# Two-layer attention and mixture-of-experts kernel: bf16 stacks of 96 rows become float32r half stacks of 48 rows, masks of 64 rows, and a rotation without the swap matmul

## The edit

- The parts are two of float32r instead of three of bf16. A stack has three products of parts (48 rows) instead of six (96). Two heads share a buffer: the even head lies in partitions 0 to 63, the odd one in 64 to 127, and the matmuls name the half of the array (`tile_position`).
- A row maximum's slot holds two heads with up to 512 keys each; wide rows are two items, joined by a small maximum at the end of a group. Narrow numerator slots place neighbouring heads in different PSUM banks.
- A mask is added by two matmuls of 64 rows (64 and 128 columns) in the head's own half.
- The weights' channels are permuted so that one unit of 128 rows holds the first halves of all heads and the next unit the second halves. The rotation then uses the other unit's tile: the swap matmul is gone. The items of a rotation move in the order of work.
- The residual is read into its own buffer ahead of the layer; the input goes to a temporary instead of a stack buffer. At the start and at the end of the program all first (second) projections run before the attention, where half of them ran beside it.
- A group's pair of stacks is read by 8 DMAs instead of 9 (plain and turned together: 16 instead of 18).

```diff
-PARTS = 3
-TERMS = [(0, 0), (1, 0), (2, 0), (0, 1), (1, 1), (0, 2)]
-STACK = len(TERMS) * HD
+PARTS = 2
+STACKS = [[(0, 2, 0), (0, 1, 32)], [(0, 1, 0), (0, 2, 16)]]
+ROWS = 3 * HD
+SIDE = 64
+MASK_COLUMNS = [[(0, SIDE), (0, P)], [(0, P), (SIDE, P)]]
...
-        plain = sb("plain", [P, 2, 2, GROUP * T], BF16)
-        turned = sb("turned", [P, 2, 2, GROUP * T], BF16)
+        plain = sb("plain", [P, 2, 2, PAIRS * T], F32R)
+        turned = sb("turned", [P, 2, 2, PAIRS * T], F32R)
...
-                    def swap(key):
-
-                        a, u, q = key[1:]
-                        wait_drained(pe, ("proj", a, u, q))
-                        slot = take(key)
-                        for half in range(2):
-                            cols = slice(half * HALF, (half + 1) * HALF)
-                            last = nc.tensor.matmul(slot[:, cols], perm_sb[:, a, :], qs[plan.swap[key] % 2][:, cols],
-                                                    start=True, stop=True)
-                        give(key, last)
...
                     def head(buf, par, side, j, rows_):
-                        return buf[0:rows_, par, side, j * T:(j + 1) * T]
+                        at = SIDE * (j % 2)
+                        return buf[at:at + rows_, par, side, j // 2 * T:(j // 2 + 1) * T]
+
+                    def scores(dst, j, lhs, rhs, stop=True):
+
+                        return nc.tensor.matmul(dst, lhs, rhs, start=True, stop=stop,
+                                                tile_position=(SIDE * (j % 2), 0))
+
+                    def mask(dst, j, kind_, piece):
+
+                        lo, hi = MASK_COLUMNS[kind_][piece]
+                        at = SIDE * (j % 2)
+                        return nc.tensor.matmul(dst[:, lo:hi], pick_sb[at:at + SIDE, piece, :],
+                                                mask_sb[at:at + SIDE, kind_, piece, lo:hi], start=False,
+                                                stop=hi - lo == P, tile_position=(at, 0))
...
                             slot = take(item)
+
+                            place = lambda k: k % 2 * HALF + k // 2 * (HALF // 2)
                             for k in range(heads):
                                 j = heads * part + k
-                                at = k * (2 * HALF // heads)
-                                dst = slot[:, at:at + w]
-                                last = nc.tensor.matmul(
-                                    dst, head(turned, g % 2, 1, j, rows_)[:, kb * P:(kb + 1) * P],
-                                    head(turned, g % 2, 0, j, rows_)[:, lo:lo + w], start=True, stop=not diagonal)
-                                if diagonal:
-                                    last = nc.tensor.matmul(dst[:, 0:P], idb[:], mask_sb[:, 0, :],
-                                                            start=False, stop=True)
+                                at = place(k)
+                                last = scores(slot[:, at:at + w], j,
+                                              head(turned, g % 2, 1, j, rows_)[:, kb * P:(kb + 1) * P],
+                                              head(turned, g % 2, 0, j, rows_)[:, lo:lo + w], stop=not masked)
+                                for piece in (0, 1) if masked and k % 2 else ():
+                                    for n in (k - 1, k):
+                                        last = mask(slot[:, place(n):place(n) + P], n, 0, piece)
                             give(item, last)
                         elif kind == "den":
                             g, j, qb = item[2:5]
                             slot = take(item)
                             for half in range(2):
                                 cols = slice(half * HALF, (half + 1) * HALF)
-                                last = nc.tensor.matmul(slot[:, cols], head(plain, g % 2, 0, j, STACK)[:, qb * P:(qb + 1) * P],
-                                                        head(plain, g % 2, 1, j, STACK)[:, cols], start=True, stop=True)
+                                last = scores(slot[:, cols], j, head(plain, g % 2, 0, j, ROWS)[:, qb * P:(qb + 1) * P],
+                                              head(plain, g % 2, 1, j, ROWS)[:, cols])
                             give(item, last)
...
-                            link(nc.vector.tensor_copy(parts[:, par, 0, :], src))
-                            link(nc.vector.tensor_tensor(rest[:], src, parts[:, par, 0, :], ALU.subtract))
-                        else:
-                            link(nc.vector.tensor_copy(parts[:, par, 1, :], rest[:]))
-                            nc.vector.tensor_tensor(parts[:, par, 2, :], rest[:], parts[:, par, 1, :],
-                                                    ALU.subtract).then_inc(split_done, 1)
-                            dve.wait_ge(split_done, job + 1)
+                        link(nc.vector.tensor_copy(parts[:, par, 0, :], src))
+                        nc.vector.tensor_tensor(parts[:, par, 1, :], src, parts[:, par, 0, :].bitcast(F32),
+                                                ALU.subtract).then_inc(split_done, 1)
...
-                            slot = filled(dve, key)
-                            nc.vector.tensor_tensor(rot, slot[:], table_sb[:, 1, :], ALU.mult).then_inc(drained(key), 1)
+                            link(nc.vector.tensor_tensor(rot, qs[(u ^ 1) % 2], table_sb[:, 1, :], ALU.mult))
...
-                            nc.vector.tensor_tensor(rot, rot, cosq, ALU.add).then_inc(rot_done, 1)
+                            nc.vector.tensor_tensor(rot, cosq, rot, ALU.add if u % 2 else ALU.subtract).then_inc(rot_done, 1)
...
-    blocks = ([(j, qb) for j in range(0, GROUP, 2) for qb in range(TT // 2)]
-              + [(j, qb) for j in range(GROUP) for qb in range(TT // 2, TT)])
+    blocks = [(pr, qb, c) for pr in range(PAIRS) for qb in range(TT) for c in range(1 + qb // (TT // 2))]
```

More of the change, by code:

```diff
@@ L25 @@
 GROUPS = HEADS // GROUP
-PARTS = 3
-TERMS = [(0, 0), (1, 0), (2, 0), (0, 1), (1, 1), (0, 2)]
-STACK = len(TERMS) * HD
+PARTS = 2
[3 more added lines that the diff above has]
+MASK_COLUMNS = [[(0, SIDE), (0, P)], [(0, P), (SIDE, P)]]
+PAIRS = GROUP // 2
+LOADS = 2 * sum(len(x) for x in STACKS)
 SCALE = 1.0 / 4.0
@@ L39 @@
 F32 = mybir.dt.float32
+F32R = mybir.dt.float32r
 I32 = mybir.dt.int32
@@ L66, in closes, with rotary @@
     return i == NSTEP - 1 or STEPS[i + 1][0] != STEPS[i][0]
-def project_first(q):
[L85 to L95, removed]
+def rotary(a, tensor, at, q):
+    u, v = 2 * tensor, 2 * tensor + 1
+    items = [(at, ("proj", a, u, q)), (at, ("cosine", a, u, q)), (at + 1, ("proj", a, v, q))]
+    if a == 0:
+        items += [(at + 1, ("split", a, u, 0, q)), (at + 2, ("parts", a, u, 0, q))]
+    items += [(at + 2, ("rotate", a, u, q)), (at + 2, ("cosine", a, v, q)), (at + 2, ("split", a, u, 1, q)),
+              (at + 3, ("parts", a, u, 1, q))]
+    if a == 0:
+        items += [(at + 3, ("split", a, v, 0, q)), (at + 3, ("parts", a, v, 0, q))]
+    return items + [(at + 3, ("rotate", a, v, q)), (at + 4, ("split", a, v, 1, q)), (at + 4, ("parts", a, v, 1, q))]
@@ L102, in project_second @@
[L102 to L110, removed]
@@ L114, in finish @@
+    return sorted(items + rotary(1, 0, 20, q) + rotary(1, 1, 27, q), key=lambda x: x[0])
 def finish(q):
@@ L191, in second_attention @@
     return attention(1, q, merged(beside, others))
[L194 to L199, removed]
 def items_of_start():
@@ L206, in items_of_start @@
     groups = [(0, ("group", 0, 1, 0)), (NSTEP, ("group", 0, 2, 0)), (2 * NSTEP, ("group", 0, 3, 0))]
-    before, later = parted(project_first(0))
-    return (alone(before) + [("group", 0, 0, 0)]
-            + attention(0, 0, merged(groups, later, [x for x in project_first(1) if x[1][0] not in ("v", "table")]))
+    return (alone(project_first(0)) + [("group", 0, 0, 0), ("residual", 0)]
+            + attention(0, 0, merged(groups, [(at + NSTEP + 2, x) for at, x in project_first(1) if x[0] not in ("v", "table")]))
             + alone(values) + [("group", 0, 0, 1)])
@@ L218, in items_of_loop, with diagonal @@
     return (attention(0, 1, merged(finish(-1), project_second(0), groups, maxima(0, 0, 3 * NSTEP + 3)))
-            + second_attention(0, merged(project_first(2), [(3 * NSTEP, ("group", 0, 0, 2))])))
+            + second_attention(0, merged([(0, ("residual", 1))], project_first(2), [(3 * NSTEP, ("group", 0, 0, 2))])))
 def items_of_end():
     alone = lambda part: [x for _, x in part]
-    before, later = parted(project_second(0))
-    return (alone(merged(finish(-1), before)) + [("group", 1, 0, 0)] + alone(merged(later, maxima(0, 0, 2)))
+    return (alone(merged(finish(-1), project_second(0))) + [("group", 1, 0, 0)] + alone(maxima(0, 0, 2))
             + second_attention(0, []) + alone(finish(0)))
+def diagonal(s):
+    half, kb, lo, w = STEPS[s % NSTEP]
+    return lo == kb * P
 class Plan:
-    USE_SLOT = ("turn", "proj", "swap", "v", "num", "den", "max", "op", "lat", "gate")
```

(99 more changed lines are left out.)

212 lines of the change are left out of this document (113 added, 99 removed).

## The program it belongs to

```python
# first layer: numerators with rotation, denominators without, no maximum taken
q_rot = jnp.einsum('bhci,cij->bhcj', q, R)
k_rot = jnp.einsum('bhci,cij->bhcj', k, R)
attn_num = jnp.exp(jnp.einsum('bhqd,bhkd->bhqk', q_rot, k_rot) / scale)
attn_den = jnp.exp(jnp.einsum('bhqd,bhkd->bhqk', q, k) / scale)
attn_den = jnp.sum(attn_den, axis=-1, keepdims=True)
attn = attn_num / attn_den
attn = jnp.where(causal == 0, 0.0, attn)
y = jnp.einsum('bhqk,bhkd->bhqd', attn, v)
...
# second layer: rotation by halves, causal softmax
q = apply_rope(q)
k = apply_rope(k)
scores = jnp.einsum('bhqd,bhkd->bhqk', q, k) / np.sqrt(HEAD_DIM)
scores = jnp.where(causal, scores, -jnp.inf)
attn = jax.nn.softmax(scores, axis=-1)
...
x = x + mla_attention(rmsnorm(x, norm1_w), Wq, Wdkv, Wuk, Wuv, Wo, ln_g, ln_b)
x = x + moe(rmsnorm(x, norm2_w), gate_w, gate_b, W1, b1, W2, b2)
```

## Baseline

| | before |
|---|---|
| time, median of 3 | 4738.03 us (4732.85 to 4738.55) |
| span of the profiled execution | 4740.0 us |
| TensorE busy | 3735.1 us (79%), 21740 matmul records |
| TensorE weight loads | 1782.1 us (38%), overlapping the matmuls |
| VectorE busy | 2234.8 us (47%) |
| ScalarE busy | 2394.6 us (51%) |
| GpSimd busy | 407.4 us (9%) |

### Its profile

One profiled execution on the slowest core, in us unless ns is written; L12 is line 12 of the kernel. 1 busy time (PEld: TensorE's weight loads), 2 busy tenths in 40 slices (PEclk: granted clock), 3 DMA queues, 4 the chain that ended last, 5 costly groups with the idle time before them and its releaser, 6 DMA issues. The chain is left out here.

```text
span 4740.0 us, 58354 instructions
## 1 busy us (share of the span) xinstructions
PE 3735.1 (79%) x21740; PEld 1782.1 (38%) x21741; DVE 2234.8 (47%) x3777; ACT 2394.6 (51%) x3653; POOL 407.4 (9%) x290
## 2 busy tenths in 40 slices
PE   4878887888788778877887788778877576198889
PEld 2223333433343333333333343334333333176556
DVE  4433565356535643564356435643565554022222
ACT  1868743874487448744874487448733032011111
POOL 1000000000000000000000000000000100522222
PEclk8989998999899989998999899989998788599999
DMA  5434224322532253224322531343133221211111
GB/s 126 94 81 84 60 53 107 79 59 54 116 76 52 63 113 70 52 59 110 75 54 63 109 79 46 68 108 81 47 70 78 55 42 50 85 44 46 39 42 39
DMA packets 195793, 335.04 MB, mean 71 GB/s; under 512 B 30926, under 2 KB 67919, under 8 KB 194272
## 3 DMA queue, kind: packets, MB, share of 16 engines
q1 hardware_dynamic: 184768, 305.12, 29.0%
q0 software_dynamic: 10752, 26.26, 1.8%
HBM read 221.27 MB, written 110.58 MB: 70 GB/s over the span
## 5 line engine op out<-in xcount | busy, mean ns | idle before, releaser
L830 ACT ACTIVATE prob<-slot 128x1024 f32<-128x1024 f32 (+2 forms) x1280 | 1183.5, 938 | 1376.6 <-PE slot L730 894.8
L837 ACT ACTIVATE slot<-slot 128x1024 f32<-128x1024 f32 x1024 | 1044.9, 1021 | 80.2 <-PE slot L738 80.2
L726 PE MATMUL slot<-turned 99*128 99x512 bf16 (+6 forms) x3072 | 803.5, 337 | 296.0 <-issue 89.3
L1068 DVE TENSOR_REDUCE maxes<-slot 128x1 f32<-128x768 f32 (+7 forms) x768 | 704.0, 954 | 316.9 <-PE slot L755 313.7
L738 PE MATMUL slot<-plain 96*128 96x512 bf16 x2048 | 626.6, 398 | 123.9 <-ACT slot L837 67.3
L770 PE MATMUL o_bank<-prob,vs 128*17 128x512 f32 (+3 forms) x6144 | 678.5, 516 | 19.0 <-ACT o_sb L848 8.7
L752 PE MATMUL slot<-turned 96*128 96x512 bf16 (+3 forms) x1536 | 425.7, 357 | 218.7 <-DMA turned<-head_parts 137.3
L726 PEld LDWEIGHTS slot<-turned 96*128 96x128 bf16 (+1 forms) x3072 | 280.8, 100 | 745.1 <-issue 262.9
L730 PE MATMUL slot<-mask_sb,idb 128*128 128x128 bf16 x2048 | 402.6, 225 | 0.0
L868 POOL TENSOR_TENSOR tmp<-tmp,table_sb 128x1024 f32<-128x1024 f32 x68 | 166.4, 2447 | 2647.3 <-ACT tmp L813 1638.3
L752 PEld LDWEIGHTS slot<-turned 96*128 96x128 bf16 x1536 | 133.0, 105 | 509.3 <-DVE maxes L1068 164.3
(11 more groups left out here) (143 smaller groups left out, 3575.0 us busy)
## 6 DMA issues: line engine op xcount, KB each, us to landing
head_parts<-parts SPq DMA_DIRECT2D x312, 256.0 KB
turned<-head_parts SPq DMA_DIRECT2D x455, 128.0 KB, 7.7
plain<-head_parts SPq DMA_DIRECT2D x231, 128.0 KB, 6.9
turned<-head_parts SPq DMA_DIRECT2D x65, 384.0 KB, 5.9
turned<-head_parts SPq DMA_DIRECT2D x65, 256.0 KB, 5.7
plain<-head_parts SPq DMA_DIRECT2D x33, 384.0 KB, 4.7
xs<-in_x SPq DMA_DIRECT2D x10, 1024.0 KB, 17.5
rows<-xn SPq DMA_DIRECT2D x9, 1024.0 KB, 4.3
```

What stands on the lines that cost most here:

```text
L726: last = nc.tensor.matmul(dst, head(turned, g % 2, 1, j, rows_)[:, kb * P:(kb + 1) * P], head(turned, g % 2, 0, j, rows_)[:, lo:lo + w], s ...
L830: nc.scalar.activation(dst.rearrange("p (h n) -> p h n", h=heads)[:, :, 0:w], slot[:].rearrange("p (h n) -> p h n", h=heads)[:, :, 0:w], A ...
L837: nc.scalar.activation(slot[:], slot[:], ACT.Exp, scale=SCALE, accum_out=sums[:, qb, h:h + 1]).then_inc(drained(item), 1)
L1068: nc.vector.reduce_max(maxes[:].rearrange("p (j t) -> p j t", t=TT)[:, j:j + heads, qb], slot[:].rearrange("p (h n) -> p h n", h=heads)[:, ...
```

## Measured

The kernel now needs 7.0% more time.

The kernel after takes 5065.2 us (median of 3, 5057.55 to 5077.55), 1.070 times the time of before (95% interval 1.067 to 1.072). It is slower, where 4370 us was forecast.

A forecast was written before the change was run, and what follows sets the result against it. The prediction took ScalarE to bound the first layer, TensorE and VectorE to be busiest in the second. From 4738 us it took 440 for eight sequences and added 70 for start and end: about 4370 us, range 4190 to 4590.

The forecast's parts named there:

- Scores at half the cost: Scores and masks on TensorE: float32r at bf16 rate, two heads side by side, 178 us a sequence become 94.
- Swap and splits: Eight swaps, 16 us a sequence, go; twelve splits lose a cast and subtraction each, 25 us of VectorE a sequence.
- The gain by layers: Attention in each sequence: 25 us won in the first layer, 30 us in the second, 440 us for eight sequences.
- The charge for the start: Start and end of the program: projections no longer run beside attention, 70 us charged.
- The rival named: Scores and masks: float32r streams like float32, 355 us a sequence, kernel about 5450 us; any slower result given 0.10.

## Afterwards

### Why the prediction was wrong

**The main cause: the granted clock.** The prediction added up TensorE's work at full clock and took the clock as unchanged. It wasn't: over the sequences the mean granted clock fell from 0.92 to 0.71, and the sequences took 3980 us instead of 3660, which is the whole loss; the experts, untouched, took 776 us instead of 780. The clock has two levels here, 2.4 and 1.2 GHz. Most of the loss lies in the first layer: at a clock of 0.69 to 0.77 instead of 0.95 to 0.97 it took 275 to 293 us instead of 251 to 256. At the end of one of them TensorE ran at 1.2 GHz for 61.6 us, busy 60 us of them, while ScalarE, the engine that was to bound this layer, was busy only 63%. At that level the product with the values, which the change doesn't touch, took 1.91 us instead of 1.05.

**Why the clock fell.** In these runs it followed the rows of the array that the matmuls put to work. With the old kernel's score matmuls cut from 96 (99) to 48 rows, and not one instruction added or moved, the clock fell from 0.91 to 0.69 and the time rose from 4736 to 5958 us (one run). With the new kernel's numerators and denominators raised from 48 (50) to 64 rows, most of the new rows being zeros, the clock rose from 0.736 to 0.783 and the time fell from 5065 to 4908 us. With two matmuls of 64 rows added in each numerator and maximum slot, their results unused, it rose to 0.867 and the time fell to 4837 us. It isn't TensorE's busy time: with an added matmul of 32 rows in each score slot TensorE was busy 95% of the sequences, at a clock of 0.60 there, and the kernel took 6994 us (one run); with 128 rows in the same matmul the clock was 0.89 and the time 5356 us. The Trainium skill, "TensorE: Matmul & The Clock Gate", Part 1, says that the default state is throttled and that activity releases the throttle. The runs agree that the clock follows what TensorE does, and a busy engine with few rows at work did not hold it: with 48 rows the old kernel's TensorE was busy 94% of the sequences at a clock of 0.67.

**Scores at half the cost: wrong in size, at full clock too.** The prediction took float32r at the bf16 rate and two heads side by side, so that 178 us of scores and masks in a sequence would become 94. Side by side worked: two float32r matmuls of 512 columns took 0.66 us in the same half of the array and 0.35 us in different halves. "TensorEngine Tiling (Array Packing)" of the Trainium skill, Overview, gives up to 2 times for 64 rows or fewer. The 1.9 times seen here (0.66/0.35) agree. The rate is what failed: 512 columns of float32r took 0.33 us, where 0.44 ns a column made it 0.22 in bf16, and a weight load took 0.18 us instead of 0.10. So two masked heads of 256 columns took 0.29 us instead of 0.34, a gain of 15% and not of half, and two heads of 512 columns 0.35 instead of 0.45. The denominators, over a third of the score columns, have one head to a slot, and a slot's two matmuls share one half: the slot took 0.66 us instead of 0.54, a loss. A float32r pair leaves the array idle part of the time, as two added bf16 matmuls of 512 columns cost 0.10 us more and not 0.22. That it is the loading of float32r weights was not tried alone.

**Swap and splits: right but for a size, and worth little.** The swap matmuls went, and a split fell to two instructions of 0.995 and 1.733 us. The prediction counted 2.05 us a split for the cast and the subtraction that went; as the subtraction that stayed took 1.733 us instead of 1.352, some 1.6 us are left. VectorE's busy time over the sequences fell from 1942 us (of 3660) to 1786 (of 3980). It could not pay for a slower TensorE.

**The gain by layers: the first layer lost, the second did not gain.** The 25 us of the first and 30 us of the second layer supposed that TensorE would leave the path. In the first layer it became the bound: it was busy 277 of 292 us, where it had been busy 223 of 251. The second layer took 223 to 228 us instead of 216 to 221, and here the clock is not all: in the run with two added matmuls of 64 rows it had its old clock back (0.88 to 0.90, before 0.89 to 0.91) and took 218 to 220 us, with no gain. What bounds it is not shown. A sequence took 514 us instead of 472. The charge for the start was not the error; the first sequence's rows were stored 37 us later, within the 70 us charged for start and end.

**The rival named was the wrong one.** The prediction's way to a slower kernel was float32r at float32's rate (5450 us). The rate wasn't that bad (0.33 us for 512 columns, where that rival had 0.49 for 256); a clock that falls because the new matmuls use less of the array was not considered, though the windows of before showed it falling from 1.00 to 0.94 between a first and a second layer.

**What stays open.** What the change would take at the old clock no run shows. With the clock at 0.867 and some 205 us of added matmuls the kernel is still 2.3% slower than before, and what is missing lies in the first layer (262 to 271 us instead of 251 to 256). The dearer denominators alone make 128 x 0.12 = 15 us a sequence, an estimate; how much is theirs, the added work's or the remaining clock's is not separated. Rows of 64 brought the new kernel's clock to 0.783 only; what share of the rest is due to rows, to the idle time of the float32r pairs or to something else no run shows. The new order of items and the residual's own buffer were not tried alone; TensorE's idle time over the sequences fell (3660 - 2944 = 716 us before, 3980 - 3385 = 595 after), so they don't show as a new wait.

### What to carry to other kernels

A matmul made narrower in rows can cost time instead of saving it, if the freed rows are what held TensorE's clock: here half the rows at the same columns made the kernel 26% slower (4736 to 5958 us). Before halving the rows of a kernel's commonest matmul, work out its sum at both clock levels, and afterwards read the granted clock beside the busy time, as a TensorE that is busy 90% can be one at half clock. Two row tiles paid here only where two independent matmuls for different halves stood next to each other; an item that holds one head lost.

### What was not expected of the hardware

- Work that is thrown away can pay: 4096 bf16 matmuls of 64 rows and 512 columns made the kernel 228 us faster, and zeroed rows (64 instead of 48) 157 us.
- Half clock can last although TensorE is busy: it stayed at 0.50 for 105.8 us, and in the first 61.6 of them TensorE was busy 60.
- A change between a matmul of 128 rows and float32r matmuls in 64-row halves is dear: the added matmul of 128 rows cost 0.33 us in a denominators' slot, where a bf16 matmul of 512 columns takes 0.22; two side by side in the halves, with no such change, cost 0.10. The Trainium skill's "TensorEngine Tiling (Array Packing)", Tiling Modes, says that changing the tiling mode drains TensorE. The 0.33 us are in line with that, but a wait of the float32r weight load for the array's rows was not separated from it.
